# Two transformer layers on eight cores: half of the middle projections moved beside the first attention group, tiles turned on TensorE, residual sums in one VectorE step

## The diff under test

Four things are changed.

1. **Middle split.** The middle runs the feed-forward part of layer 0 for all eight groups, but the projections of groups 0 to 3 (the first sequence) only. The projections of groups 4, 5 and 6 (72 chunks of eight matmuls) lie beside the first attention group, those of group 7 (24 chunks) beside the second. The turned tiles for the projections go to a scratch in device memory and come back by group (`h_out`, `h2_in`).
2. **Turning.** All tiles are turned by TensorE, eight 128x128 transposes each: 96 normed tiles through `p_t` with a ScalarE eviction, 32 GELU tiles and 32 layer 1 feed-forward tiles through the two `ab` banks with a VectorE eviction. Eight of these 160 were already turned so.
3. **Residual stream.** The norm after a part was one step that scaled and shifted (ScalarE or VectorE), and a GpSimd step then added it to x. Now one VectorE step computes o * scale + x, and the shift (a number per row) is left out of the stream: GpSimd sums the shifts of a row in `M.shift`, and the last norm adds the sum. A norm on the stream subtracts the mean of a row, so that it doesn't see the missing shift. The last sum `z` goes from GpSimd to VectorE.
4. **Squares.** The square of the keys in the middle goes from VectorE to ScalarE.

```diff
 def middle(self):
     self.put("middle")
-    for G in range(7):
+    halves = [h for g in range(4) for h in ((self.q_first, g), (self.q_second, g))]
+    for G in range(8):
         for ti in range(4):
             self.f_tile(4 * G + ti)
...
         self.mix("r", G + 1, 2.3)
         for p in range(4):
             self.keys(G + 1, p)
-        for ti in range(4):
-            self.v_tile(4 * G + ti)
...
-        for p in range(4):
-            self.qk(G, True, p)
...
-        for p in range(4):
-            self.qk(G, False, p)
+        if G == 0:
+            self.after(20.0, lambda: self.h2_in(0))
+        else:
+            half, g = halves[G - 1]
+            half(g)
+    self.put("wp_load")
+    self.after(20.0, lambda: self.h2_in(4))
+    self.q_first(3)
+    self.q_second(3)
+    self.put("prefetch")
+    for J in range(NK):
+        self.put("kvq", J)
+    self.bound(0)
     self.beside()

+def q_first(self, g):
+    self.until("h2_in", g)
+    for ti in range(4):
+        self.v_tile(4 * g + ti)
+    for p in range(2):
+        self.qk(g, True, p)
+
+def q_second(self, g):
+    for p in range(2, 4):
+        self.qk(g, True, p)
+    for p in range(4):
+        self.qk(g, False, p)
+    self.after(2.5, lambda: self.h2_in(g + 1 if g < 3 else 5))

 def beside(self):
...
-    for is_q in (True, False):
-        for p in range(4):
-            self.n_qk(6, is_q, p)
-    for T in range(28, 32):
-        self.n_f_tile(T)
-    for T in range(28, 32):
-        self.n_v_tile(T)
...
+    n, free = 0, 4
+    for G in (4, 5, 6):
+        for _ in self.projections(G):
+            n += 1
...
+            while self.n_att * (72 - free) < 64 * (n - free):
+                self.go(1)

+def first_ffn(self):
+    last = self.projections(7)
+    for _ in range(6):
+        next(last)
+        yield 0.0
+    self.until("a_flip", 3)
+    self.again(0)
+    for T in range(4):
+        if T == 3:
+            self.again(3)
+        for w in self.w_post(T, T < 2):
+            yield w
+            yield next(last)
+    yield from last
+    self.sums()
+    self.bound(1)
+    yield from self.gate_up(0)

 # TensorE: turning (the same for h3_flip)
+elif step == "a_flip":
+    n, = k
+    b, who = P.ab["a_flip", n]
+    ab_free(pe, S_, who)
+    pe.wait_ge(S_.gelu, n + 1)
+    a = M.ar[:, n % 4 * D:(n % 4 + 1) * D]
+    for c in range(DC):
+        ins = nc.tensor.transpose(M.abt[b][:, c * 128:(c + 1) * 128], a[:, c * 128:(c + 1) * 128], M.ident[:])
+    ins.then_inc(S_.a_turned, 1)

 # SyncE: the transposing DMAs
-    nc.sync.dma_start_transpose(out=dst, in_=M.h[n % 2][:]).then_inc(
-        S_.d_turned[P.d_turn[kind, T][0]], 16)
...
-    nc.sync.dma_start_transpose(out=dst, in_=M.ar[:, ti * D:(ti + 1) * D]).then_inc(S_.a_turned[ti], 16)
...
-    nc.sync.dma_start_transpose(out=dst, in_=M.ht[T % 2][:]).then_inc(S_.turned3[T % 2], 16)
+elif step == "h_out":
+    T, = k
+    n = P.turn_n["c", T]
+    sp.wait_ge(S_.flipped, n + 1)
+    go(out=SCR["h"][T], in_=M.h[n % 2][:]).then_inc(S_.h_out[n % 2], 16)
+elif step == "h2_in":
+    G, = k
...
+    go(out=h2_of(M, G)[:].rearrange("p (t e) -> p t e", e=D),
+       in_=SCR["h"][4 * G: 4 * G + 4].rearrange("t p e -> p t e")).then_inc(S_.h2_in, 16)

 # ScalarE: the norm's own step goes, eviction of turned tiles comes
-elif step == "f_norm":
-    do(o[:], o[:], AF.Identity, scale=c(15), bias=c(17)).then_inc(S_.f_norm, 1)
...
+    do(dst, src, AF.Identity).then_inc(S_.flipped, 1)

 # residual sums: GpSimd to VectorE (x1 and x3 alike)
-elif step == "x2":
-    e.tensor_tensor(x[:], x[:], o[:], op=ALU.add).then_inc(S_.x2, 1)
+elif step == "x2":
+    T, = k
+    x, o, c = M.xt[(32 + T) % 4], M.o[(24 + T) % 3], place(M.f_n, T)
+    v.wait_ge(S_.f_fac, T + 1)
+    v.wait_ge(S_.xt_in[(32 + T) % 4], 16 * ((32 + T) // 4 + 1))
+    e.scalar_tensor_tensor(x[:], o[:], c(15), x[:], op0=ALU.mult, op1=ALU.add).then_inc(S_.x2, 1)

+def shifted(g, nc, M, sems, c, T, first=False):
+    out = M.shift[:, T:T + 1] if first else c(16)
+    ins = nc.gpsimd.tensor_scalar(out, c(12), c(15), -1.0, op0=ALU.mult, op1=ALU.mult)
+    if not first:
+        sems.t_pow.on(ins)
+        g.wait_ge(sems.t_pow.sem, sems.t_pow.n)
+        ins = nc.gpsimd.tensor_tensor(M.shift[:, T:T + 1], M.shift[:, T:T + 1], c(16), op=ALU.add)
+    return ins
```

More of the change, by code:

```diff
@@ L74, in __init__ @@
         self.x2_in, self.x3_out = some("x2_in", 3), some("x3_out", 3)
-        self.w_in, self.turned3 = some("w_in", NW), some("turned3", 2)
+        self.w_in = some("w_in", NW)
         self.z_in, self.out = some("z_in", 2), some("out", 2)
@@ L86, in __init__ @@
         self.d_agg, self.d_fac = one("d_agg"), one("d_fac")
-        self.normed, self.turned, self.d_turned = one("normed"), one("turned"), some("d_turned", 2)
-        self.flip_act = one("flip_act")
+        self.normed, self.turned, self.h_out = one("normed"), one("turned"), some("h_out", 2)
+        self.h2_in = one("h2_in")
+        self.flipped = one("flipped")
         self.v0, self.v0_bias = one("v0"), one("v0_bias")
@@ L184, in __init__ @@
         t2 = [sb("b_t4", D, BF16)]
+        top, self.off = self.off, e1 - 8 * KB
+        late = [sb(f"b_t{i}", D, BF16) for i in range(5, 9)]
+        self.off = top
         self.f_n, self.c_n = norm("b_post"), norm("b_pre2")
@@ L194, in __init__ @@
         t2_at = self.off
-        self.t2 = [sb(f"b_t{i}", D, BF16) for i in range(4)] + t2
+        self.t2 = [sb(f"b_t{i}", D, BF16) for i in range(4)] + t2 + late
         self.mu = sb("b_mu", 16, F32)
@@ L257, in psum @@
         self.acc = [p_t[:].bitcast(F32), p_n[:]]
+        self.abt = [ab.bitcast(BF16) for ab in self.ab]
         self.gb = [p_n[:], ps[:, 2048:2560], ps[:, 2560:3072]]
@@ L326, in t2_free @@
         return
-    if who[0] == "kh":
+    if who[0] == "middle":
+        w.wait_ge(sems.x2, 32)
+        for T in (30, 31):
+            stored(w, sems, P, T)
+    elif who[0] == "kh":
         w.wait_ge(sems.ka, who[1] + 1)
@@ L384, in ab_free @@
         w.wait_ge(sems.dn_ev, 2 * who[1] + who[2] + 1)
+    elif who[0] == "a_flip":
+        w.wait_ge(sems.a_flipped, who[1] + 1)
+    elif who[0] == "h3_flip":
+        w.wait_ge(sems.h3_flipped, who[1] + 1)
     elif who[0] == "gate":
@@ L404, in o_free, with stored, t2_sem, h2_of @@
         w.wait_ge(sems.x1, k - 3 + 8 + 1)
-def by_dma(kind, T):
-    return kind != "a" or T >= 8
 def turned(w, sems, P, kind, T):
[L414 to L418, removed]
+    w.wait_ge(sems.flipped, P.turn_n[kind, T] + 1)
+def stored(w, sems, P, T):
+    at, n = P.h_out[T]
+    w.wait_ge(sems.h_out[at], n)
+def t2_sem(sems, k):
+    return sems.t2_out[k if k < 5 else k - 5]
+def h2_of(M, G):
+    return M.h2[1 if G in (4, 6) else 0]
 def att_rows(M, T):
@@ L522, in take_ab, with turn_ab @@
         self.ab_had[bank] = who
+    def turn_ab(self, *who):
+        self.take_ab(*who, bank=self.n_ab % 2)
     def take_ot(self, *who):
@@ L545, in apply @@
             used()
-            self.after(0.0 if by_dma(kind, T) else 2.2, flip)
+            self.after(2.4, flip)
         def flip():
+            n = self.turn_n[kind, T]
+            if n:
+                self.until("flip", *self.turn_at[n - 1])
             if before is not None:
@@ L666, in root @@
             self.put("o_root", T)
[L667 to L671, removed]
+            self.after(3.2, add)
         def add():
@@ L690, in piece @@
             self.until("flip", "b", 4 * G + 3)
+            self.mix_n[which, G, c] = len(self.mix_at)
+            self.mix_at.append((which, G, c))
             self.put("mix", which, G, c)
@@ L748, in out, with h2_in @@
             self.after(12.0, lambda: self.load_xt(32 + T + 4))
-        self.after(4.6, norm)
+        self.after(4.6, add)
+    def h2_in(self, g):
+        for ti in range(4):
+            self.until("h_out", 4 * g + ti)
+        self.put("h2_in", g)
     def v_tile(self, T):
-        self.until("flip", "c", T)
         self.take_pair("v1", T)
@@ L795, in middle, with sums @@
                 self.keys(G + 1, p)
[L796 to L801, removed]
-                self.v_tile(4 * G + ti)
[L803 to L806, removed]
-            for p in range(4):
-                self.qk(G, True, p)
-                if p == 3:
-                    self.until("flip", "b", 4 * G + 11)
-                    self.mix("k", G + 2, 2.2)
-            for p in range(4):
-                self.qk(G, False, p)
-            if G % 4 == 3:
-                self.after(4.0, lambda s=G // 4: self.bound(s))
+            if G < 6:
+                for ti in range(4):
+                    self.after(1.0 + 4.2 * ti, lambda G=G, ti=ti: self.prep1(G + 2, ti))
+                self.after(22.0, lambda G=G: (self.until("flip", "b", 4 * G + 11), self.mix("k", G + 2, 2.2)))
+            if G == 0:
+                self.after(20.0, lambda: self.h2_in(0))
+            else:
+                half, g = halves[G - 1]
[8 more added lines that the diff above has]
+        self.bound(0)
```

(233 more changed lines are left out.)

313 lines of the change are left out of this document (127 added, 186 removed).

## What the kernel has to compute

```python
x = x + _layernorm(attn0(_layernorm(x)))      # 1 head of width 1024, tril(S)/32 (zeros, not -inf), softmax
x = x + _layernorm(ffn0(_layernorm(x)))       # r = sigmoid(xr @ W_r.T); k = relu(xk @ W_k.T)**2; out = r * (k @ W_v.T)
                                              # xr, xk: a row mixed with the row before it
h = _layernorm(x)
Q, K, V = h @ Wq, h @ Wk, h @ Wv              # 16 heads of width 64
A = softmax(Q @ K.T / 8) @ V                  # per head, every row sees all 2048 rows
x = x + _layernorm(h + gelu(A) @ Wpost)       # the attention function adds its own input
h = _layernorm(x)
x = x + _layernorm(ffn1(h))                   # (silu(h @ wg.T) * (h @ wu.T)) @ wd.T, hidden width 3072
```

## The kernel as it stood

| what | value |
|---|---|
| time, median of 3 runs | 3055.63 us (3051.88 to 3058.34) |
| profiled execution: own time, span of its slowest core | 3058.34 us, 3058.3 us |
| TensorE (PE) busy | 2804.0 us, 92% of the span |
| ScalarE (ACT) busy | 1667.0 us, 55% |
| VectorE (DVE) busy | 1375.5 us, 45% |
| GpSimd (POOL) busy | 691.4 us, 23% |
| chain that ended last, by engine | PE 77%, DVE 7%, issue 5%, DMA 4%, ACT 3%, POOL 3% |
| mean granted TensorE clock by core | 0.971 to 0.975 |

### One profiled run, no edit

One profiled execution on the slowest core, in us unless ns is written; L12 is line 12 of the kernel. 1 busy time (PEld: TensorE's weight loads), 2 busy tenths in 40 slices (PEclk: granted clock), 3 DMA queues, 4 the chain that ended last, 5 costly groups with the idle time before them and its releaser, 6 DMA issues.

```text
span 3058.3 us, 58130 instructions; the slowest of 8 cores (3048.8 to 3058.3 us)
## 1 busy us (share of the span) xinstructions
PE 2804.0 (92%) x20426; PEld 1291.3 (42%) x20806; DVE 1375.5 (45%) x2336; ACT 1667.0 (55%) x1756; POOL 691.4 (23%) x1164
## 2 busy tenths in 40 slices
PE   6889998799999978878999989989989999999998
PEld 3434443344444433333444444444444444444433
DVE  2545577466566532242253262262252352442543
ACT  3343434244443457866647848758758658668210
POOL 2344546133333301020030040030030120220311
PEclk9999999899999999998999999999999999999999
DMA  8664868778756542738654544444554454353442
GB/s 159 163 175 135 188 142 175 155 174 174 173 142 149 130 136 77 182 104 192 173 150 152 163 142 158 153 150 140 146 164 156 125 180 146 120 184 123 115 141 90
DMA packets 357804, 458.40 MB, mean 150 GB/s; under 512 B 210832, under 2 KB 241552, under 8 KB 356368
## 3 DMA queue, kind: packets, MB, share of 16 engines
q1 hardware_dynamic: 340656, 414.81, 46.7%
q0 software_dynamic: 16864, 39.85, 9.0%
HBM read 361.25 MB, written 105.91 MB: 153 GB/s over the span
## 4 chain that ended last, share of the span: by engine, by line
PE 77%; DVE 7%; issue 5%; DMA 4%; ACT 3%; POOL 3%; SPq 1%; DVEq 0%; POOLq 0%; ACTq 0%
PE ps L1068 11%; PE ps L1354 11%; PE ps L1361 11%; PE ps L1372 9%; PE ps L1061 9%; PE ps L1318 8%; PE p_t L1334 5%; PE p_n L1334 4%; PE ps L1181 3%; PE ps L1106 3%; PE p_n L1061 2%; DVE c_o L1812 1%; ACT c_pt L1517 1%; DMA b_hx<-r_h 1%; DMA a_wkT<-l_wkT 1%
## 5 line engine op out<-in xcount | busy, mean ns | idle before, releaser
L1517 ACT ACTIVATE c_pt<-ps,negm 128x1024 bf16<-128x1024 f32 x1024 | 1081.3, 1113 | 361.0 <-PE ps L1320 360.9
L1354 PE MATMUL ps<-c_h,c_wg 128*128 128x512 bf16 x1383 | 334.6, 382 | 42.7 <-DMA c_h<-c_h 23.3
L1842 DVE SCALAR_TENSOR_TENSOR c_th<-c_th,ps 128x512 f32<-128x512 f32 x192 | 132.1, 688 | 518.6 <-ACT c_th L1530 518.6
L1318 PE MATMUL ps<-c_q,c_k 64*128 64x512 bf16 x1024 | 316.2, 384 | 49.9 <-ACT c_pt L1517 39.5
L1361 PE MATMUL ps<-c_h,c_wu 128*128 128x512 bf16 x1523 | 361.1, 379 | 0.7
L1372 PE MATMUL ps<-c_wd,c_hh 128*128 128x512 bf16 x1475 | 338.7, 380 | 16.3 <-DVE c_o L1806 10.3
L1320 PE MATMUL ps<-c_q,c_k 64*128 64x512 bf16 x1024 | 317.3, 385 | 0.0
L1334 PE MATMUL p_t<-c_v,c_pt 128*128 128x65 bf16 x4096 | 278.7, 196 | 24.3 <-DVE c_ar L1788 24.3
L1334 PEld LDWEIGHTS p_t<-c_v,c_pt 128*128 128x128 bf16 x4096 | 187.0, 98 | 220.1 <-issue 219.9
L1334 PE MATMUL p_n<-c_v,c_pt 128*128 128x65 bf16 x4096 | 272.6, 194 | 0.0
L277 POOL TENSOR_SCALAR c_pof<-c_pof 128x1 f32<-128x1 f32 x32 | 6.1, 192 | 1147.9 <-DVE c_pof L272 1147.9
(11 more groups left out here) (204 smaller groups left out, 3853.7 us busy)
## 6 DMA issues: line engine op xcount, KB each, us to landing
c_wg<-s_wg SPq DMA_DIRECT2D x192, 256.0 KB, 2.9
c_wu<-s_wu SPq DMA_DIRECT2D x192, 256.0 KB, 3.8
c_v<-s_v SPq DMA_DIRECT2D x64, 576.0 KB, 5.6
s_x<-r_xt SPq DMA_DIRECT2D x64, 512.0 KB, 5.1
c_k<-s_k SPq DMA_DIRECT2D x64, 512.0 KB, 4.4
r_xa<-x SPq DMA_DIRECT2D x32, 512.0 KB, 4.8
r_xt<-x SPq DMA_DIRECT2D x32, 512.0 KB, 4.1
r_xa<-s_x SPq DMA_DIRECT2D x32, 512.0 KB, 5.5
```

What stands on the lines that cost most here:

```text
L1318: mm(bank[:, 0:512], k_[0:64, tc * 128:(tc + 1) * 128], q_[0:64, :], start=True, stop=True, tile_position=(0, 0))
L1354: ins = mm(M.ab[0], M.wg[n % NW][:, dc * 128:(dc + 1) * 128], M.h3[:, dc * TG:(dc + 1) * TG], start=(dc == 0), stop=(dc == DC - 1))
L1517: do(M.pt[n % 4][:], M.pair[n % 2], AF.Exp, bias=M.negm[:, at:at + 1]).then_inc(S_.exp, 1)
L1842: e.scalar_tensor_tensor(M.cth[n % 2][:], M.cth[n % 2][:], 1.0, M.ab[0], op0=ALU.add, op1=ALU.mult).then_inc(S_.gate_ev, 1)
```

## On the chip

The edit cost 2.6% of the run time.

The changed kernel took 3155.59 us (median; 3125.02 to 3260.01), the kernel before 3056.58 us beside it. Some runs of either kernel were disturbed by a lower clock on one die; the ratio leaves them out: 1.0261, with a 95% interval from 1.0206 to 1.0317. The change made the kernel 2.6% slower. The profiled execution took 3125.02 us, its slowest core 3124.0 us.

The account below looks back on a forecast made before the run. The prediction took TensorE to bound the kernel nearly everywhere; middle 49, first two groups 12 and end 6 us saved, less layer 0's 16 and the steady groups' 29, gave 22 us less: 3033 us, range 2998 to 3064.

Parts of the forecast that it names:

- too few projections lay beside the first attention groups: First two attention groups: TensorE busy 385.9 of 466 us; 40 chunks, 71 us, move there from the middle.
- sized by its own busy time, 0.61 us: Each turned tile costs TensorE 0.61 us; six steady groups with 8 tiles each become 29 us longer.
- The strongest way to the other side: Turned tiles block banks, costing another 0.6 us each in steady groups and layer 0; late keys; about 3080 us; slower: 0.2.
- the late keys: The first head's keys come back from memory late; counted within the about 3080 us case, without a size of its own.
- The residual sums: They leave GpSimd and ScalarE, which aren't the bound, and shorten waits only; no term in the sum.
- 49 us less: Middle: 71 us of chunks moved out, 34 us more for 56 turned tiles, some 12 us idle gone.
- 12 of 26 idle us: Middle: some 12 of TensorE's 26 idle us go with the transposing DMAs.
- forecast 12 us shorter: First two attention groups: 454 instead of 466 us, with 71 us moved in and some 12 us idle.
- forecast 6 us shorter: The end: shorter chains from norm to turned tile, about 6 us less.
- forecast 16 us longer: Layer 0: 32 turned tiles add 20 us, of which its 68 idle us hide a little; 16 us more.

## Afterwards

### Why the prediction was wrong

The prediction said 22 us faster, 3033 us, since too few projections lay beside the first attention groups; the kernel became 2.6% slower. **The main cause is the turning of the 64 tiles of the last stage (GELU and feed-forward) by TensorE: with these turned by DMA again, and all else of the change kept, the kernel took 3015.99 us, a ratio of 0.9845 to the kernel before instead of 1.0261.** The profiled span fell by 107.3 us, from 3124.0 to 3016.7; before the change it was 3058.3, so that the other parts together gained 41.6 us.

- **A turned tile was sized by its own busy time, 0.61 us. It cost 1.72 us in a steady group.** This is the step that failed most. The forecast was 29 us for 48 tiles in the six steady attention groups (the last six of layer 1's eight); putting the turning back to DMA took 82.6 us out of them (1373.3 to 1290.7), 13.8 us a group. That run took out the transposes, VectorE's copies and the waits at both together; how the 82.6 us divide among them is read from the trace. The waits are the largest part: 64.5 against 23.9 us in six groups. A turned tile takes one of the two accumulation banks (where TensorE's results stand) until VectorE has copied it out, 0.68 us a copy, and TensorE's next step in its fixed order wants that bank; or TensorE stands at the tile before VectorE has normed it. The transposes are smaller: from the start of a turned tile to the start of what follows it goes 0.44 to 0.55 us, 21 to 26 us for the 48. And after some of these waits matmuls run slower. The timeline of PE in two steady groups of the changed kernel (start, length, instruction, and in brackets the idle time ahead and what ended it):

```profile
1547.75 0.61 PE L1409 MATMUL ps<-ident,c_ar 128*128 128x128 bf16 x8 [1.20 <-DVE c_a L1884]
1549.73 3.61 PE L1452 MATMUL ps<-c_wd,c_hh 128*128 128x512 bf16 x16 [1.38 <-DVE c_a L1884]
...
1773.69 0.61 PE L1409 MATMUL ps<-ident,c_ar 128*128 128x128 bf16 x8 [1.20 <-DVE c_a L1884]
1775.67 5.30 PE L1452 MATMUL ps<-c_wd,c_hh 128*128 128x512 bf16 x16 [1.38 <-DVE c_a L1884]
```

  Behind the same two waits, of 1.20 and 1.38 us, sixteen matmuls take 3.61 us in the first group and 5.30 us in the second. The windows of the slow stretch and of what follows it show the granted clock (the column before the last two):

```profile
1775.70:1780.90 5.20, 5.20 (x16) 1.87 (x18) 0.81 (x1) 0.00 (x0) 0.74 (x3) 0.67 0.01 3
1780.90:1785.50 4.60, 4.60 (x39) 2.10 (x40) 1.50 (x2) 3.40 (x3) 0.00 (x0) 1.00 0.00 0
```

  0.67 of full speed is a stretch partly at the level of 1.2 GHz, and 1.00 is 2.4 GHz throughout. Such a stretch stands at two places of a group: behind these two waits, and behind a wait of about 2.0 us for a copy out. Over the six groups nine of these twelve places are slow (4.92 to 5.30 us for sixteen matmuls, 14.3 us more than at 3.61), both of the first group and one of the fourth are not, and waits of 2.45 and 1.78 us elsewhere in the group were not followed by one. Measured from one of its steps to the same step of the next, a group takes 225.9 us with no slow stretch, 227.4 with one and 229.2 to 229.6 with two. So of the 82.6 us some 41 are waits, 21 to 26 transposes and 14 the clock; a few us are in no row. The Trainium skill ("TensorE: Matmul & The Clock Gate", A second HAM failure mode) describes this kind of loss: small idle times of TensorE around accumulation banks let its clock go back and forth between the two levels, and throughput suffers. The trace agrees at nine of the twelve places, with up to 5.30 against 3.61 us; the waits themselves are the largest part of the loss here.
- **The strongest way to the other side was named, and undersized.** It said that a turned tile blocks a bank and costs another 0.6 us. The extra in the steady groups was 1.1 us (1.72 less 0.61), and the late keys that it added to it did not show: no wait of TensorE for the first head's keys is in the trace.
- **The residual sums were counted as no gain in the steady groups. There the rest of the change saved 28.6 us** (1319.3 to 1290.7 with the turning by DMA in both). What differs in these groups is nearly only the residual stream: in one steady group a scaling on VectorE of 1780 ns a tile on average and a GpSimd sum of 2349 ns became one VectorE step of 1276 ns, and VectorE's norm behind it fell from 1644 to 812 ns on average. Before, these scalings and norms took 0.81 us at the median and up to 2.9 us; it is the long ones that went. TensorE's wait for the attention's division on VectorE fell from 24.3 to 8.2 us in six groups, and all its waits from 43.3 to 23.9. Each of those waits (about 4 us) had a slow stretch behind it too, 4.19 to 5.38 us where 3.61 is usual, 6.8 us in all; behind the waits of 1.3 to 1.6 us that are left there is none. "Not the bound" was true of the busy shares, and wrong for the few places where TensorE stands at VectorE's last step. The residual stream was not undone by itself.
- **In the middle (feed-forward of layer 0 and part of layer 1's projections) the moved work was right and the idle time wrong.** 49 us less were forecast, 7.5 more were measured (602.2 to 609.7). TensorE's busy time fell by 36.5 us (576.0 to 539.5), where 37 were forecast. The forecast let 12 of 26 idle us go with the transposing DMAs, and a wait of 13.5 us for a tile turned by DMA did go; but the idle time rose to 70 us. Part of that is a new wait: the buffer of a normed tile is held until the turned tile has been stored. With that hold alone taken away the middle fell by 27.3 us, to 582.4, and the whole from a ratio of 1.0261 to 1.0168. The other 48 idle us there, 30.9 of them TensorE standing at a turned tile whose norm waits for GpSimd's factors, were left in that run; that these come from transposes placed too early in TensorE's fixed order is argued from the waits, and was not tried.
- **The first two attention groups were forecast 12 us shorter and came out 7.5 us longer** (446.5 to 454.0). The 40 chunks of eight matmuls that were moved here did fill the stage: TensorE's busy time rose from 366.5 to 430.0 us and its granted clock from 0.93 to 0.98. But 24 us of idle time were left where the forecast had 12, and the eight turned tiles cost 10.4 us (443.6 with them turned by DMA). The forecast put the start of this stage at 1062 us, 20 us before the middle's last step; by a cut there the stage would go from 466 to 454 us, as forecast, and that match is luck: the 20 us are work of the middle.
- **The end was forecast 6 us shorter and became 7.7 us longer.** The forecast had no term for its eight turned tiles: with DMA turning it took 200.2 us instead of 217.2, at a granted clock of 0.99 instead of 0.95. **Layer 0** was forecast 16 us longer and became 10.7 us shorter, although 31 more tiles are turned in its stretch: TensorE's busy time rose by 10.4 us (20 were forecast), and its idle time fell from 68.4 to 47.4. Which part of the change gave that was not isolated.

The Trainium skill ("VectorE: DVE Perf Modes", Rules for kernel authors) advises TensorE for a 128x128 transpose where the result may land in PSUM, and the transposing DMA otherwise. Here the result could not stay in PSUM: VectorE copied each turned tile to the buffer that the next matmuls read. Taken by that condition the rule asks for the DMA, and this case's measurement agrees: in the steady groups, where TensorE was busy 96% of the time before, eight tiles turned by TensorE cost 13.8 us a group, and by DMA the group was that much shorter.

### What to carry to other kernels

Price a step that is put into a busy engine's fixed order by what it makes that engine wait for (the buffer it takes, the copy that frees it, the input that isn't there yet) and by the clock after the wait, not by its own length. A transfer that is slow and off the path can be cheaper than a fast step on it: the transposing DMAs of the steady groups took 3.3 and 7.4 us at the median to land (GELU and feed-forward tiles), and the group was shorter with them. When a change has several parts, look at each stage for itself: here a gain of 28.6 us and a loss of 82.6 us lay in the same six groups, and only undoing one part showed both. And cut both kernels at the same step: a cut 20 us too early made one stage look as forecast.

### What the runs showed of the hardware

Waits of 1 to 2 us, each too small to matter alone, were in nine of twelve like places followed by slower matmuls: the granted clock read 0.67 for the 5.2 us behind waits of 1.20 and 1.38 us, and 16 matmuls took 5.30 instead of 3.61 us. The same waits in the first steady group had no such stretch behind them, so a wait's length alone does not tell. With the last stage's tiles turned by DMA the six steady groups show a clock of 1.00 and waits of 23.9 us in all. Stores of 256 KB from the middle's tile buffers took 2.1 to 24.0 us to land, 7.3 at the median; a buffer whose release hangs on one must allow for the long ones.
